# The router's two choices from one eight-wide maximum and index search

### Which function is being tuned?

```python
x = hidden_states.reshape(-1, H)                    # 896 tokens x 256
probs = softmax(x @ gate_w.T, axis=-1)              # 8 experts
w, idx = top_k(probs, 2)
w = w / jnp.sum(w, axis=-1, keepdims=True)
combine = zeros((T, E)).at[arange(T)[:, None], idx].add(w)
# for each expert e with its weights gup, dn and its column ce of combine:
g, u = jnp.split(x @ gup.T, 2, axis=-1)
acc = acc + ce[:, None] * (silu(g) * u @ dn.T)
```

### What does the change do?

The router's VectorE part now sorts out the eight scores of a token with `max` (the eight largest, in order) and `max_index` (their positions). The first two positions are compared with 0 to 7, which gives both one-hot rows at once, and the rows of both choices are made in one product, one sum and one cast. The gate is the exponential of the second score less the first. VectorE's part of stage rt4 has moved into rt3. The planned times of the stages, and `WARM`, are unchanged.

```diff
-RC = 20
+RC, RP = 6, 4
...
-                    w.wait_ge(s("rchain"), RC * b + 8)
+                    w.wait_ge(s("rchain"), RC * b + 2)
                     for cs, mat in ((slice(0, 8), tri), (slice(8, 16), ones)):
                         t = e.matmul(ps[:, bk, cs], mat[:, :], chosen[:, b, :], start=True, stop=True)
...
-                e.tensor_reduce(q["mx"], ps[0:NQ, bk, 0:8], AX.X, ALU.max).then_inc(s("rmax"), 1)
+                e.max(m8[:, b, :], ps[0:NQ, bk, 0:8]).then_inc(s("rmax"), 1)
                 w.wait_ge(s("rmax"), b + 1)
-                e.tensor_scalar(r["t"], ps[0:NQ, bk, 0:8], q["mx"], None, ALU.subtract).then_inc(bank_sem("rt0", b), 1)
+                e.max_index(ix[:, b, :], m8[:, b, :], ps[0:NQ, bk, 0:8]).then_inc(bank_sem("rt0", b), 1)
...
-                e.scalar_tensor_tensor(r["e1"], r["t"], 0.0, dec[:, :], ALU.is_equal, ALU.mult).then_inc(s("rchain"), 1)
-                first_of(e, w, c + 1, r["e1"], q["a"], r["o1"])
+                e.tensor_tensor(hot[:, b, :, :], ix[:, b, 0:2].unsqueeze(2).to_broadcast([NQ, 2, NE]), number[:, :, :],
+                                ALU.is_equal).then_inc(s("rchain"), 1)
+                w.wait_ge(s("rchain"), c + 1)
+                e.tensor_tensor(chosen[:, b, :], hot[:, b, 0, :], hot[:, b, 1, :], ALU.add).then_inc(s("rchain"), 1)
+            elif stage == "rt3":
+                ex, one, inv = (gates[:, b, k:k + 1] for k in range(3))
+                w.wait_ge(s("rexp"), b + 1)
+                e.tensor_scalar(one, ex, 1.0, None, ALU.add).then_inc(s("rchain"), 1)
                 w.wait_ge(s("rchain"), c + 3)
-                w.wait_ge(s("rexp"), b + 1)
-                e.scalar_tensor_tensor(r["p2"], r["o1"], -2.0, r["u"], ALU.mult, ALU.add).then_inc(s("rchain"), 1)
-            elif stage == "rt3":
+                e.reciprocal(inv, one).then_inc(s("rchain"), 1)
                 w.wait_ge(s("rchain"), c + 4)
-                e.tensor_reduce(q["v2"], r["p2"], AX.X, ALU.max).then_inc(s("rchain"), 1)
-                w.wait_ge(s("rchain"), c + 5)
-                e.scalar_tensor_tensor(r["e2"], r["p2"], q["v2"], dec[:, :], ALU.is_equal,
-                                       ALU.mult).then_inc(s("rchain"), 1)
-                w.wait_ge(s("rchain"), c + 6)
-                e.tensor_reduce(q["b"], r["e2"], AX.X, ALU.max).then_inc(s("rchain"), 1)
-                w.wait_ge(s("rchain"), c + 7)
-                e.scalar_tensor_tensor(chosen[:, b, :], r["e2"], q["b"], r["o1"], ALU.is_equal,
-                                       ALU.add).then_inc(s("rchain"), 1)
-                e.tensor_scalar(r["o2"], r["e2"], q["b"], None, ALU.is_equal).then_inc(s("rchain"), 1)
-            elif stage == "rt4":
-                e.tensor_scalar(q["s1"], q["v2"], 1.0, None, ALU.add).then_inc(s("rchain"), 1)
-                w.wait_ge(s("rchain"), c + 10)
-                e.reciprocal(q["s2"], q["s1"]).then_inc(s("rchain"), 1)
-                w.wait_ge(s("rchain"), c + 11)
-                e.tensor_scalar(XN[:, b, D:D + 1], q["s2"], tg[0:NQ, 3:4], None, ALU.mult).then_inc(s("rchain"), 1)
-                e.scalar_tensor_tensor(XN2[b][:, D:D + 1], q["v2"], q["s2"], tg[0:NQ, 3:4], ALU.mult,
+                e.tensor_scalar(XN[:, b, D:D + 1], inv, tg[0:NQ, 3:4], None, ALU.mult).then_inc(s("rchain"), 1)
+                e.scalar_tensor_tensor(XN2[b][:, D:D + 1], ex, inv, tg[0:NQ, 3:4], ALU.mult,
                                        ALU.mult).then_inc(s("rchain"), 1)
...
-                e.tensor_tensor(r["u"], ps[0:NQ, bk, 0:8], base_[:, k, :], ALU.add).then_inc(s("rchain"), 1)
+                w.wait_ge(s("rchain"), c + 1)
+                e.tensor_tensor(place_[:, b, :], ps[0:NQ, bk, 0:8], base_[:, k, :], ALU.add).then_inc(s("rplace"), 1)
                 e.tensor_tensor(base_[:, j, :], ps[0:NQ, bk, 8:16], base_[:, k, :],
                                 ALU.add).then_inc(bank_sem("rt4", b), 1)
-                at = c + 14
-                for oh, s_, i_ in ((r["o1"], q["a"], i1), (r["o2"], q["b"], i2)):
-                    w.wait_ge(s("rchain"), at)
-                    e.tensor_tensor(r["t"], r["u"], oh, ALU.mult).then_inc(s("rchain"), 1)
-                    w.wait_ge(s("rchain"), at + 1)
-                    e.tensor_reduce(s_, r["t"], AX.X, ALU.add).then_inc(s("rchain"), 1)
-                    w.wait_ge(s("rchain"), at + 2)
-                    e.tensor_copy(i_[:, b:b + 1], s_).then_inc(s("rchain"), 1)
-                    at += 3
+                w.wait_ge(s("rplace"), RP * b + 1)
+                e.tensor_tensor(at_hot[:, b, :, :], hot[:, b, :, :],
+                                place_[:, b, :].unsqueeze(1).to_broadcast([NQ, 2, NE]), ALU.mult).then_inc(s("rplace"), 1)
+                w.wait_ge(s("rplace"), RP * b + 2)
+                e.tensor_reduce(pos_f[:, b, :], at_hot[:, b, :, :], AX.X, ALU.add).then_inc(s("rplace"), 1)
+                w.wait_ge(s("rplace"), RP * b + 3)
+                e.tensor_copy(pos[:, b, :], pos_f[:, b, :]).then_inc(s("rplace"), 1)
...
-                    for sem_, v in emptied(("rt0", b)):
-                        w.wait_ge(sem_, v)
-                    e.activation(R["u"][:, b, :], R["t"][:, b, :], ACT.Exp).then_inc(s("rexp"), 1)
+                    w.wait_ge(s("rmax"), b + 1)
+                    e.activation(gates[:, b, 0:1], m8[:, b, 0:1], ACT.Exp, bias=m8[:, b, 1:2],
+                                 scale=-1.0).then_inc(s("rexp"), 1)
...
-                    for z, (i_, rows) in enumerate(((i1, XN[:, b, :]), (i2, XN2[b]))):
-                        w.wait_ge(s("rchain"), RC * b + 17 + 3 * z)
-                        e.indirect_dma_start(xs, bass.IndirectOffsetOnAxis(ap=i_[:, b:b + 1], axis=0), rows,
+                    w.wait_ge(s("rchain"), RC * b + RC)
+                    w.wait_ge(s("rplace"), RP * b + RP)
+                    for z, rows in enumerate((XN[:, b, :], XN2[b])):
+                        e.indirect_dma_start(xs, bass.IndirectOffsetOnAxis(ap=pos[:, b, z:z + 1], axis=0), rows,
                                              None).then_inc(s("scatter"), 16)
```

More of the change, by code:

```diff
@@ L391, in build @@
         aTs = HTf[:, 1536:1984], HTf[:, 512:960]
-        R = {n: sb("r_" + n, [NQ, NB, NE]) for n in ("e1", "o1", "e2", "o2", "p2", "t", "u")}
-        r1 = {n: sb("q_" + n, [NQ, NB]) for n in ("mx", "v2", "a", "b", "s1", "s2", "d")}
-        i1, i2 = sb("i1", [NQ, NB], U32), sb("i2", [NQ, NB], U32)
+        m8, ix = sb("m8", [NQ, NB, NE]), sb("ix", [NQ, NB, NE], U32)
+        hot, at_hot = sb("hot", [NQ, NB, 2, NE]), sb("at_hot", [NQ, NB, 2, NE])
+        place_ = sb("place", [NQ, NB, NE])
+        gates = sb("gates", [NQ, NB, 4])
+        pos_f, pos = sb("pos_f", [NQ, NB, 2]), sb("pos", [NQ, NB, 2], U32)
         cnt = sb("cnt", [NQ, NE + 1], I32)
-        dec = sb("dec", [NQ, NE])
+        number = sb("number", [NQ, 2, NE])
         ebase = sb("ebase", [NQ, NE])
@@ L1242, in vector_attention @@
                     split_low(e, w, *i)
-                elif stage in ("rt1", "rt2", "rt3", "rt4", "rt5"):
+                elif stage in ("rt1", "rt2", "rt3", "rt5"):
                     vector_route(e, w, stage, *i)
@@ L1350, in vector_route @@
         def vector_route(e, w, stage, b):
-            r = {n: R[n][:, b, :] for n in R}
-            q = {n: r1[n][:, b:b + 1] for n in r1}
             c = RC * b
@@ L1424, in vector_experts @@
                 w.wait_ge(sem_, v)
-            e.tensor_tensor(R["t"][:, 0, :], base_[:, 0, :], ebase[:, :], ALU.subtract).then_inc(s("cnt0"), 1)
+            e.tensor_tensor(place_[:, 0, :], base_[:, 0, :], ebase[:, :], ALU.subtract).then_inc(s("cnt0"), 1)
             w.wait_ge(s("cnt0"), 1)
-            e.tensor_copy(cnt[:, 0:NE], R["t"][:, 0, :]).then_inc(s("cnt0"), 1)
-            e.tensor_reduce(r1["d"][:, 0:1], R["t"][:, 0, :], AX.X, ALU.max).then_inc(s("cnt0"), 1)
+            e.tensor_copy(cnt[:, 0:NE], place_[:, 0, :]).then_inc(s("cnt0"), 1)
+            e.tensor_reduce(gates[:, 0, 3:4], place_[:, 0, :], AX.X, ALU.max).then_inc(s("cnt0"), 1)
             w.wait_ge(s("cnt0"), 3)
-            e.tensor_copy(cnt[:, NE:NE + 1], r1["d"][:, 0:1]).then_inc(s("cnt"), 1)
+            e.tensor_copy(cnt[:, NE:NE + 1], gates[:, 0, 3:4]).then_inc(s("cnt"), 1)
             w.wait_ge(s("scatter"), 32 * NB)
@@ L1910, in pool_attention @@
                     e.iota(ebi[:, 0, :], pattern=[[NT, NE]], base=0, channel_multiplier=0).then_inc(s("rconst"), 1)
-                    e.iota(ebi[:, 1, :], pattern=[[-1, NE]], base=NE, channel_multiplier=0).then_inc(s("rconst"), 1)
+                    e.iota(ebi[:, 1, :], pattern=[[1, NE]], base=0, channel_multiplier=0).then_inc(s("rconst"), 1)
                     w.wait_ge(s("rconst"), 1)
@@ L1914, in pool_attention @@
                     w.wait_ge(s("rconst"), 2)
-                    e.tensor_copy(dec[:, :], ebi[:, 1, :]).then_inc(s("rconst"), 1)
+                    e.tensor_copy(number[:, :, :], ebi[:, 1, :].unsqueeze(1).to_broadcast([NQ, 2, NE])).then_inc(
```

(1 more changed line is left out.)

### Where does the old version spend its time?

How to read it: one execution, slowest core, us unless ns; L and a number is a source line. 1 busy time by engine, 2 the same in 40 slices (tenths; PEclk the granted TensorE clock), 3 DMA queues, 4 the chain that set the end, 5 groups by cost and what they waited for, 6 DMA issues and landing times.

```text
span 581.6 us, 13614 instructions
## 1 busy us (share of the span) xinstructions
PE 555.4 (95%) x5542; PEld 477.1 (82%) x5542; DVE 408.8 (70%) x831; ACT 319.4 (55%) x632; POOL 271.9 (47%) x237
## 2 busy tenths in 40 slices
PE   8999999999989999999999999998999999999994
PEld 8776667677657878888888888877899999979994
DVE  7877568578696666777767867767677677746652
ACT  3554555555664665566555556654465656636641
POOL 3755655765740164657567465731203233421424
PEclk9999999999999999999999999999999999999998
DMA  8910840000000000000000000019374567726112
GB/s 259 357 45 2 318 194 3 1 3 2 2 2 1 2 1 2 8 9 17 18 9 18 10 25 1 25 26 414 91 253 149 170 213 253 259 32 236 28 20 26
DMA packets 24091, 50.92 MB, mean 88 GB/s; under 512 B 7072, under 2 KB 17104, under 8 KB 20688
## 3 DMA queue, kind: packets, MB, share of 16 engines
q1 hardware_dynamic: 18560, 45.20, 21.4%
q0 software_dynamic: 4224, 3.70, 3.6%
q10 hardware_dynamic: 1232, 1.01, 0.6%
HBM read 37.89 MB, written 13.31 MB: 88 GB/s over the span
## 4 chain that ended last, share of the span: by engine, by line
PE 81%; DVE 7%; ACT 5%; POOL 4%; issue 2%; DMA 1%; POOLq 0%; DVEq 0%; ACTq 0%
PE ps L59 15%; PE ps L60 14%; PE ps L61 14%; PE ps L607 5%; PE ps L750 4%; PE ps L625 4%; PE ps L768 4%; PE ps L738 4%; ACT P L1642 3%; DVE KN L1140 3%; PE ps L641 3%; PE ps L515 2%; PE ps L816 2%; POOL P L1947 2%; PE ps L522 2%
## 5 line engine op out<-in xcount | busy, mean ns | idle before, releaser
L1947 POOL TENSOR_SCALAR P<-P,rinv 112x487 f32<-112x487 f32 x56 | 88.2, 1588 | 50.9 <-DVE rinv L1183 50.7
L1140 DVE TENSOR_REDUCE KN<-ps 112x4 f32<-112x1500 f32 x32 | 55.0, 1719 | 28.7 <-PE ps L607 28.6
L424 POOL DMA_INDIRECT out<-WS,rows_i x16 | 28.7, 1791 | 92.5 <-ACT WS L1789 89.0
L60 PE MATMUL ps<-XGf,WH 128*128 128x256 f32 x252 | 71.3, 283 | 0.0
L61 PE MATMUL ps<-XGf,WL 128*128 128x256 f32 x252 | 71.3, 283 | 0.0
L59 PE MATMUL ps<-XGf,WH 128*128 128x256 f32 x252 | 71.3, 283 | 0.0
L1886 POOL TENSOR_TENSOR sr<-sv,mhalf 125x32 f32<-125x32 f32 x13 | 70.7, 5435 | 1.1
L1521 DVE TENSOR_TENSOR WL<-WR,WH 128x1024 fp32r<-128x1024 f32 x48 | 57.1, 1219 | 13.6 <-ACT WH L1843 10.0
L1642 ACT ACTIVATE P<-ps 125x1344 f32<-125x1344 f32 x32 | 41.3, 1292 | 32.8 <-PE ps L625 32.8
L1705 ACT ACTIVATE P<-ps,nm 112x487 f32<-112x487 f32 x64 | 41.9, 664 | 31.7 <-DVE nm L1175 31.7
L1843 ACT ACTIVATE WH<-WR 128x1024 fp32r<-128x1024 f32 x48 | 48.7, 1049 | 0.1
(11 more groups left out here) (290 smaller groups left out, 1546.1 us busy)
## 6 DMA issues: line engine op xcount, KB each, us to landing
WR<-in_gupT SPq DMA_DIRECT2D x16, 1024.0 KB, 7.2
WR<-in_dwnT SPq DMA_DIRECT2D x8, 1024.0 KB, 10.3
xs<-ZT SPq DMA_DIRECT2D x14, 516.0 KB, 6.0
CT<-in_ctxT SPq DMA_DIRECT2D x1, 2250.0 KB, 11.1
P<-xs SPq DMA_DIRECT2D x7, 256.0 KB, 10.8
P<-xs SPq DMA_DIRECT2D x9, 128.0 KB, 2.6
Wk<-in_L_xattn_Wk SPq DMA_DIRECT2D x2, 512.0 KB, 11.1
Wv<-in_L_xattn_Wv SPq DMA_DIRECT2D x2, 512.0 KB, 11.1
```

Of the source, the lines that this page charges most:

```text
L60: e.matmul(out, ah, bl, start=False, stop=False)
L1140: e.tensor_reduce(heads(KN[b % 2][0:NQ, 3, :])[:, 4 * k:4 * k + 4, 16], ps[0:NQ, 0:4, 0:NC], AX.X, ALU.max, negate=True).then_inc(s("smax" ...
L1947: e.tensor_scalar(P[:, k, 0:487], P[:, k, 0:487], rinv[:, k:k + 1], None, ALU.mult).then_inc(s("psc"), 1)
```

### How fast was the old version?

| | before |
|---|---|
| median of 3 runs | 584.75 us (584.33 to 585.51) |
| span of the profiled execution | 581.6 us |
| TensorE (PE) busy | 555.4 us, 95% |
| VectorE (DVE) busy | 408.8 us, 70%, 831 instructions |
| ScalarE (ACT) busy | 319.4 us, 55% |
| GpSimd (POOL) busy | 271.9 us, 47% |

### What did the forecast say?

The prediction took TensorE to bound batches 0 to 6, and only the last batch's router to lie on the chain of waits. Its sum was 584.75 - 0.28 - 0.2 = about 584.3 us, 8 times in 10 between 583.2 and 585.3.

### Faster or slower?

The edit hardly moved the run time (-0.19%).

| | before | after |
|---|---|---|
| median of 20 runs | 584.41 us (583.38 to 585.51) | 582.95 us (582.06 to 585.27) |
| span of the profiled execution | 581.6 us | 581.1 us |
| VectorE busy, instructions | 408.8 us, 831 | 396.3 us, 759 |
| TensorE busy | 555.4 us | 554.3 us |

The ratio to the kernel before is 0.9981, 95% interval 0.9974 to 0.9988: 1.1 us faster (0.7 to 1.5). The two medians by themselves differ by 1.46 us; the text goes by the ratio.

A forecast was written before the change was run, and what follows sets the result against it.

The forecast's parts named there:

- the most likely case: Whole kernel: time within 0.2% of before, given a chance of 0.68, against 0.22 for faster and 0.10 for slower.
- The forecast's term for it: Batches 0 to 6: of some 16 us VectorE time saved in all, nearly all unawaited, only 0.2 us of gain counted.
- A clear gain would need the scores' banks to be released sooner, and TensorE's 1.7 us of idle time bound it: Attention: VectorE's shorter queue frees the scores' banks sooner, giving 583.0 us; chance of faster 0.22.
- The last batch's shorter choice is hidden by the 26 dummy transposes: Last router: choice ends near 408.8 instead of 410.33, but the counting matmul stays near 410.45; 1.5 us becomes VectorE idle time.
- The four steps behind the counting matmul begin 0.28 us sooner, since the gates are out of their way: Last batch's tail: addition, product, sum and cast start about 0.28 us sooner because VectorE finishes the gates early.
- GpSimd starts the scatter 0.81 us after the cast: Last batch: first scatter began 0.81 us after the first position's cast; the second follows GpSimd's own pace as before.
- The search operations could take over 1 us each: Last choice ends past 410.5, scatter moves 1 to 2 us, earlier batches delay TensorE: 586.3 us; chance of slower 0.10.

### Why was the prediction right or wrong?

The forecast was 584.3 us, a gain of 0.5 us, most likely within 0.2%. The kernel became 1.1 us faster (0.7 to 1.5), ratio 0.9981. Applied to the 584.75 us that the forecast started from, that is 583.6 us, inside the forecast range of 583.2 to 585.3; the raw median, 582.95 us, lies just below it. The measured ratio lies at the edge of the most likely case, a change within 0.2% (0.19%, interval 0.12 to 0.26). The direction held, and the gain forecast was a little under half of the measured one. That the time fell into the range is in part luck, since two errors of opposite sign met: the attention gave 0.97 us instead of 0.2, and the tail gave 0.2 us back where 0.28 of gain was forecast. The terms:

**The main cause: TensorE waited for VectorE at two places of the second attention. The forecast's term for it was too small, 0.2 us where 0.97 were measured.** The step that failed was reading "TensorE is busy 158.30 of 160.00 us" as "nearly all of VectorE's saved time is waited for by nobody". Behind the routers of batches 1 and 3 VectorE makes the low half of the next batches' split tokens (the tokens less their rounded high half), and TensorE's query products need it. It ended 0.15 us ahead of them before the change and 0.7 us ahead after, and the products began 0.33 us sooner each time, counted from the counting matmul (1.20 us to 0.87 at both). That is 0.66 of the 0.97 us. Putting three small instructions back into these two routers only used up the slack and cost nothing; putting six back brought the wait, 1.04 us of idle TensorE released by that low half, and cost 2.3 us in the attention (587.01 us in all, ratio 1.0041; the rest of that loss lies in the tail, at a lower granted clock). Six put back into the routers of batches 0, 2, 4 and 5 left both places alone and cost 0.84 us, 0.7 of it at batch 5, by holding up a copy that empties the bank of the next scores (ratio 0.9997). The remaining 0.3 us of the gain come in small pieces that no run isolated.

**"A clear gain would need the scores' banks to be released sooner, and TensorE's 1.7 us of idle time bound it": the wrong condition, and no bound.** What was released sooner at the two places is an operand, the low half. That the banks can hold TensorE up too is shown by the six instructions in four routers, where the scores waited for one. And the recorded idle time doesn't bound such a gain: of the 0.33 us at each place only 0.11 was recorded as idle.

**"The last batch's shorter choice is hidden by the 26 dummy transposes": right.** The choice took 0.86 us instead of 2.47 (forecast: about 0.95), and the counting matmul started 3.26 us after the scores instead of 3.41. With 10 dummies instead of 26 the changed kernel took 581.75 us (ratio 0.9955) and its scatter began 1.88 us sooner. The kernel before with the same 10 took 584.65 us (ratio 1.0015): its long choice left TensorE idle for 1.21 us, and the granted clock, which had begun to fall while the dummies still ran, was 0.52 from 408 to 412 us.

**"The four steps behind the counting matmul begin 0.28 us sooner, since the gates are out of their way": wrong.** The gates were done at 407.97, yet the first step began 0.71 us after the matmul's start, where it had been 0.51. I had taken the end of the matmul's record, 0.17 us, for the moment its result is there. With nothing queued ahead, as for batch 6, the step begins 0.22 us after the matmul's start. Behind 26 dummies it isn't: the step began 3.56 us after the first dummy before the change and 3.62 after, and 3.53 with three instructions put back at batches 1 and 3 and with six at 0, 2, 4 and 5. The gates did hold the step as well: in the kernel before with 10 dummies, where the matmul waited for the choice with nothing queued ahead of it, the step still began 0.52 us behind it. So two holds ended at about the same moment, and taking one away gained nothing. From the last scores to the first scatter the tail took 5.50 us before and 5.58 after.

**"GpSimd starts the scatter 0.81 us after the cast": right,** 0.80 us (410.69 to 411.49). The joint cast of both positions cost nothing.

**"The search operations could take over 1 us each": this did not come about.** The maximum took 0.17 us and the index search 0.09 and 0.17, since it is recorded as two instructions. So the router lost nine instructions a batch, not ten, and VectorE 12.5 us of busy time where 16 were forecast.

### What carries over to other kernels?

A busy share near 99% doesn't say that an engine waits for nobody. Look at what stands behind the shortened work in its engine's list, find who needs that, and measure the distance from its end to its reader's start: where it was 0.15 us here, shortening paid, and once it was 0.7, three instructions more cost nothing. When a chain is shortened, fillers that were sized to the old chain (here dummy transposes) have to be sized again: 10 instead of 26 brought the short chain from 0.9981 to 0.9955, and the old chain to 1.0015.

### What did the runs show that I had not expected?

Some small VectorE operations are up to three times as long while GpSimd works. The router's first comparison took 0.59 us at batch 3, within GpSimd's multiplications, and 0.17 us at the last batch. It isn't so each time: at batch 4 it took 0.17 us too, again within a multiplication. Timeline, before:

```profile
324.86 3.02 POOL L1947 TENSOR_SCALAR P<-P,rinv 112x487 f32<-112x487 f32 x2 [3.29 <-DVE rinv L1183]
...
326.47 0.59 DVE L1368 SCALAR_TENSOR_TENSOR r_e<-r_t,dec 112x8 f32<-112x8 f32 x1
...
351.41 5.24 POOL L1947 TENSOR_SCALAR P<-P,rinv 112x487 f32<-112x487 f32 x3 [4.44 <-DVE rinv L1183]
352.95 0.17 DVE L1368 SCALAR_TENSOR_TENSOR r_e<-r_t,dec 112x8 f32<-112x8 f32 x1
...
408.32 0.17 DVE L1368 SCALAR_TENSOR_TENSOR r_e<-r_t,dec 112x8 f32<-112x8 f32 x1
```

The reductions keep their 0.16 us in both places. The Trainium skill, page "SBUF — State Buffer", section "SBUF: two separate sides", says that VectorE operations with two SBUF inputs, or in a mode that uses two ports, and GpSimd's share a pair of ports that one of them holds for a whole instruction. The trace agrees in part. The lengthened operations are some of those with two SBUF inputs and some `tensor_scalar` with one, and the reductions aren't lengthened; but the addition that makes `chosen`, with two SBUF inputs, took 0.23 us within GpSimd's multiplications at each of batches 0 to 5, as it did outside them at the last batch. Nor does the length fit: one of GpSimd's multiplications takes about 1.5 us (3.02 for two), and the comparison was done 0.59 us after its start, in the midst of them. What this contention adds to the router was not measured by itself. It bears on the size of such changes: the 72 instructions that are gone took 12.5 us of VectorE's busy time, 0.17 us each, while single ones among them had taken up to 0.63 us (the comparison that marks the first choice, at batch 5).
